# Normalised rows of routed tokens made by GpSimd instead of VectorE and ScalarE

### What is the reference?

```python
def moe(h, gate_w, w1, w2, w3):          # h has been normalised: rmsnorm(h, ln2_w)
    t = h.reshape(-1, hd)
    probs = jax.nn.softmax(t @ gate_w, axis=-1)
    topw, topi = jax.lax.top_k(probs, TOPK)                 # TOPK = 2 of E = 8 experts
    topw = topw / jnp.sum(topw, axis=-1, keepdims=True)
    combine = jnp.zeros((T, E), t.dtype).at[jnp.arange(T)[:, None], topi].add(topw)
    up = jnp.einsum('th,ehf->etf', t, w1)
    gated = jax.nn.relu(up) * jnp.einsum('th,ehf->etf', t, w3)
    down = jnp.einsum('etf,efh->eth', gated, w2)
    return jnp.einsum('eth,te->th', down, combine)

h = x + attention(rmsnorm(x, ln1_w), wq, wk, wv, wo)        # 32 heads over 8 key heads, causal
out = h + moe(rmsnorm(h, ln2_w), gate_w, w1, w2, w3)
x = x + layernorm(out)
```

### Which lines change?

GpSimd makes both copies of the normalised rows, in one operation for each of the four tiles: the row of z is read twice through a broadcast and multiplied by its scale. VectorE's four scalings and ScalarE's two copies go. GpSimd does it in pair 2 of an image, after the split of the weights and ahead of the split of k, and once more after the last pair. VectorE's wait for free rows moves to the beginning of `soften`, and its last Newton step signals the scale to GpSimd by a semaphore of its own.

```diff
--- before.py
+++ after.py
@@ -867,8 +867,8 @@
         route_step = sem("route_step")
         shifted = sem("shifted")
         odds_ready = sem("odds_ready")
-        rows_ready = sem("rows_ready")
-        rows_copied = sem("rows_copied")
+        scale_ready = sem("scale_ready")
+        rows_made = sem("rows_made")
         tokens_set = sem("tokens_set")
         member_ready = sem("member_ready")
         counted = sem("counted")
@@ -1245,11 +1245,6 @@
                 act.wait_ge(shifted, b)
                 act.activation(odds[:], odds[:], ACT.Exp).then_inc(odds_ready, 1)
 
-            def copy_rows(b, i):
-
-                act.wait_ge(rows_ready, b)
-                act.copy(t_rows[:, 2 * i:2 * i + 2, 1, 0:D], t_rows[:, 2 * i:2 * i + 2, 0, 0:D]).then_inc(rows_copied, 1)
-
             def take_zT(b, i):
 
                 act.wait_ge(z_turned, 2 * (b - 1) + i + 1)
@@ -1264,10 +1259,6 @@
                     if routes(b) and k == 2:
                         if (o, what) == (3, "mix"):
                             exponential_of_logits(b)
-                        if (o, what, j) == (4, "score", 1):
-                            copy_rows(b, 0)
-                        if (o, what, j) == (4, "mix", 3):
-                            copy_rows(b, 1)
                     if what == "turn" and n % 2:
                         at_least(act, turned_in_psum, t, 2 * TURNS, par * TURNS + n + 1)
                         act.copy(probsT[:, (n + 2 * par) % 4, :], ps[:, TURN + 1, :]).then_inc(turned_taken[1], 1)
@@ -1292,8 +1283,6 @@
                 act.wait_ge(z_turned, 2 * (B - 1) + u + 1)
                 act.copy(scales[:, u // 2, u % 2, 0:D], ps[:, SCORES + u, 0:D]).then_inc(zT_taken, 1)
             exponential_of_logits(B)
-            copy_rows(B, 0)
-            copy_rows(B, 1)
 
         @block.gpsimd
         def _(pool):
@@ -1378,13 +1367,21 @@
 
                 if g == 0:
                     pool.wait_ge(tokens_set, b)
-                    pool.wait_ge(rows_copied, 2 * b)
+                    pool.wait_ge(rows_made, b * TS)
                     pool.wait_ge(slots_ready, b)
                 for n in range(GROUPS[g], GROUPS[g + 1]):
                     i, c = n % TS, n // TS
                     pool.indirect_dma_start(dram["slot_rows"], bass.IndirectOffsetOnAxis(slots[:, c, i:i + 1], 0),
                                             t_rows[:, i, c, :], None).then_inc(scattered, 16)
                 pool.wait_ge(scattered, 16 * (TS * TOPK * (b - 1) + GROUPS[g + 1]))
+
+            def make_rows(b):
+
+                pool.wait_ge(scale_ready, b)
+                for i in range(TS):
+                    row = keep["z"][:, (b - 1) * TS + i, :].unsqueeze(1).to_broadcast([P, TOPK, D])
+                    pool.tensor_scalar(t_rows[:, i, :, 0:D], row, scale_bits[:].bitcast(F32)[:, i:i + 1], None, ALU.mult).then_inc(rows_made, 1)
+                pool.wait_ge(rows_made, b * TS)
 
             def free_rows(b):
 
@@ -1407,6 +1404,8 @@
                         scatter(b - 1, k + 1)
                     if k == 1 and b > 1:
                         free_rows(b - 1)
+                    if routes(b) and k == 2:
+                        make_rows(b)
                     split_k(t, 0, 12)
                     split_q(t, 0, 0, 15)
                     split_q(t, 0, 1, 18)
@@ -1421,6 +1420,7 @@
             over_pairs(pool, pair)
             free_rows(B - 1)
             set_tokens(B)
+            make_rows(B)
 
         @block.vector
         def _(dve):
@@ -1480,6 +1480,7 @@
             def soften(b):
 
                 scale = scale_bits[:].bitcast(F32)
+                dve.wait_ge(rows_free, b)
                 dve.wait_ge(z_measured, b * TS)
                 for i in range(TS):
                     last = dve.bn_aggr(z_moments[:, i, :], z_stats[:, i, :])
@@ -1494,13 +1495,18 @@
                 yield
                 link(dve.tensor_scalar(scale_bits[:], halved[:], -1.0, float(0x5f3759df), ALU.mult, ALU.add))
                 yield
-                for _ in range(3):
+                for n in range(3):
                     link(dve.tensor_tensor(newton[:], scale, scale, ALU.mult))
                     yield
                     link(dve.scalar_tensor_tensor(newton[:], newton[:], -0.5, mean_square[:], ALU.mult, ALU.mult))
                     yield
-                    link(dve.scalar_tensor_tensor(scale, newton[:], 1.5, scale, ALU.add, ALU.mult))
-                    yield
+                    last = dve.scalar_tensor_tensor(scale, newton[:], 1.5, scale, ALU.add, ALU.mult)
+                    if n < 2:
+                        link(last)
+                        yield
+                last.then_inc(scale_ready, 1)
+                dve.wait_ge(scale_ready, b)
+                yield
                 dve.wait_ge(logits_taken, 2 * b)
                 link(dve.tensor_tensor(logits[:], logits[:], scale.unsqueeze(2).to_broadcast([P, TS, E]), ALU.mult))
                 yield
@@ -1508,14 +1514,6 @@
                 yield
                 dve.tensor_tensor(odds[:], logits[:], largest_logit[:].unsqueeze(2).to_broadcast([P, TS, E]), ALU.subtract).then_inc(shifted, 1)
                 yield
-                dve.wait_ge(rows_free, b)
-                for i in range(TS):
-                    last = dve.tensor_scalar(t_rows[:, i, 0, 0:D], tile_of(b, i), scale[:, i:i + 1], None, ALU.mult)
-                    if i < TS - 1:
-                        yield
-                last.then_inc(rows_ready, 1)
-                yield
-
             def choose(b):
 
                 dve.wait_ge(odds_ready, b)
```

### Where does the old version spend its time?

How to read it: one execution, slowest core, us unless ns; L and a number is a source line. 1 busy time by engine, 2 the same in 40 slices (tenths; PEclk the granted TensorE clock), 3 DMA queues, 4 the chain that set the end, 5 groups by cost and what they waited for, 6 DMA issues and landing times. The chain is left out here.

```text
span 1384.3 us, 26325 instructions
## 1 busy us (share of the span) xinstructions
PE 1264.2 (91%) x8604; PEld 1049.2 (76%) x8604; DVE 866.7 (63%) x2350; ACT 840.0 (61%) x2155; POOL 694.9 (50%) x710
## 2 busy tenths in 40 slices
PE   6985999999999999999999999819999999999990
PEld 3664777777777777777777777619999999999990
DVE  4683555555567655487455686447777777777753
ACT  4554766666665666566666666326666666666753
POOL 4664776767666687766778667221222222211120
PEclk9997999999999999999999999959999999999995
DMA  9933111111111202111121201047766677666624
GB/s 286 287 86 102 48 39 40 39 52 35 40 55 34 64 25 65 40 55 40 43 64 27 77 17 36 28 153 236 213 206 197 204 212 211 209 201 198 200 43 129
DMA packets 130754, 149.99 MB, mean 108 GB/s; under 512 B 8176, under 2 KB 117088, under 8 KB 130656
## 3 DMA queue, kind: packets, MB, share of 16 engines
q1 hardware_dynamic: 122496, 138.52, 32.5%
q0 software_dynamic: 8160, 10.26, 4.3%
HBM read 116.62 MB, written 32.14 MB: 107 GB/s over the span
## 5 line engine op out<-in xcount | busy, mean ns | idle before, releaser
L1240 ACT ACTIVATE probs<-ps,shift 128x256 f32<-128x256 f32 (+3 forms) x512 | 267.1, 529 | 168.6 <-DVE shift L1437 163.2
L1437 DVE CUSTOM_DVE_ANT_0 ps<-ps,causal 128x256 f32<-128x256 f32 (+3 forms) x512 | 244.3, 511 | 176.2 <-PE ps L1070 153.5
L1972 POOL DMA_INDIRECT sum_rows<-result,token x46 | 71.9, 1564 | 284.8 <-ACT result L1929 277.8
L1864 PE MATMUL ps<-rowsT_high,w_high 128*128 128x256 f32 x736 | 210.9, 286 | 2.9 <-DVE rowsT_low L1999 1.8
L1864 PE MATMUL ps<-rowsT_high,w_low 128*128 128x256 f32 x736 | 208.5, 283 | 0.0
L1864 PE MATMUL ps<-rowsT_low,w_high 128*128 128x256 f32 x736 | 208.2, 283 | 0.0
L1069 PE MATMUL ps<-k_high,q_parts 128*128 128x256 f32 (+3 forms) x512 | 183.9, 372 | 17.1 <-ACT probs L1240 10.9
L1992 DVE TENSOR_TENSOR w_low<-w_raw,w_high 128x512 fp32r<-128x512 f32 x276 | 180.7, 684 | 14.1 <-ACT w_high L1907 14.1
L1155 PE MATMUL ps<-ident,probs 128*128 128x128 f32 x1280 | 183.5, 277 | 3.2 <-DVE probsT L1592 2.5
L1907 ACT CAST w_high<-w_raw 128x512 fp32r<-128x512 f32 x276 | 160.4, 616 | 25.7 <-PEq L1655 22.9
L1165 PE MATMUL ps<-probsT,v 128*64 128x256 f32 x1280 | 168.1, 390 | 2.8 <-DVE probsT L1592 2.1
(11 more groups left out here) (238 smaller groups left out, 2738.4 us busy)
## 6 DMA issues: line engine op xcount, KB each, us to landing
w_raw<-in_w SPq DMA_DIRECT2D x69, 1024.0 KB, 5.0
slot_rows<-zeros SPq DMA_DIRECT2D x10, 1677.0 KB, 19.8
scales<-row_scales SPq DMA_DIRECT2D x124, 128.0 KB, 3.2
wq_raw<-in_wq SPq DMA_DIRECT2D x31, 256.0 KB, 2.8
rows<-slot_rows SPq DMA_DIRECT2D x23, 258.0 KB, 4.7
wkv_raw<-in_wkv SPq DMA_DIRECT2D x15, 256.0 KB, 2.8
x<-in_x SPq DMA_DIRECT2D x4, 512.0 KB, 6.1
wo<-in_wo SPq DMA_DIRECT2D x1, 2048.0 KB, 11.7
```

Of the source, the lines that this page charges most:

```text
L1240: act.activation(probs[:, u % 2, h, 0:n], ps[:, SCORES + h, 0:n], ACT.Exp, bias=shift[:, u % 2, h:h + 1], scale=-1.0, accum_out=total[:, p ...
L1437: dve.tensor_tensor_reduce(bank, bank, causal[:, S - n:S], -float(HD) ** -0.5, -NEG, ALU.add, ALU.min, shift[:, u % 2, h:h + 1]).then_inc( ...
L1864: last = pe.matmul(ps[:, UP + m % 4, at:at + BLK], parts[x][a][:, par, c, m * P:(m + 1) * P], rowsT[b][:, par, c * BLK:(c + 1) * BLK], sta ...
```

### How fast was the old version?

| | us |
|---|---|
| time before, median of three runs | 1384.79 (1382.95 to 1385.48) |
| the profiled execution, its own time | 1386.14 |
| its span, first to last instruction | 1384.3 |
| TensorE busy | 1264.2 (91%) |
| VectorE busy | 866.7 (63%) |
| ScalarE busy | 840.0 (61%) |
| GpSimd busy | 694.9 (50%) |
| the pair from 405 to 454 us: TensorE, VectorE, ScalarE, GpSimd busy | 47.19, 38.88, 30.62, 33.21 |
| the stretch from 882 to 907 us, after the last pair, the same | 15.13, 13.55, 3.23, 1.61 |

### Faster or slower?

Run time stayed within half a per cent, down by 0.32%.

| | before | after |
|---|---|---|
| time, median | 1384.43 us (9 runs, 1382.95 to 1385.48) | 1379.8 us (9 runs, 1377.11 to 1382.01) |
| ratio to before | | 0.9968, 95% interval 0.9958 to 0.9979 |
| the profiled execution's own time, and its span | 1386.14, 1384.3 us | 1379.64, 1377.8 us |

The change makes the kernel 4.6 us faster by the medians and 4.4 us by the ratio; the interval is 2.9 to 5.8 us (0.21% to 0.42% of 1384.43). The two spans differ by 6.5 us, more than the times do, so one stretch of this pair of traces must differ for a reason that is not the change.

What follows compares the result with a forecast made beforehand. TensorE was taken to bound the attention. Three waits of 1.08 us removed save 3.2 us, less some tenths for contention: 3.0 us saved, giving 1381.8 us, with a range of 1379.0 to 1385.2.

Steps and rivals of the forecast that it cites:

- The main cause: Images 2 to 4, third pair: VectorE's three scalings delay the reciprocal, so TensorE's transpose waits 1.08 us; removing them ends this.
- The 2.13 us: Third pair of images 2 to 4: time VectorE's three scalings take just ahead of the reciprocal of the softmax totals.
- The copies: Attention: ScalarE's copies end no wait of TensorE, so removing them was given no saving.
- The size of the saving: Third pair of images 2 to 4: three TensorE waits for the reciprocal go, 3 x 1.08 = 3.2 us saved.
- GpSimd's new work: Between the splits of wq and k: four operations, each between 0.60 and 1.30 us, 2.4 to 5.2 us, fit 6.25 us idle.
- no split comes later: Attention, from the split of k on: GpSimd's added operations fit its idle 6.25 us, so they delay no split.
- some tenths for contention while experts are chosen: Choice of experts: contention with GpSimd's new work takes some tenths off the 3.2 us saved, leaving 3.0 us.
- After the last pair: VectorE's chain after the attention's pairs: 0.6 us saved against 0.5 to 2 us of GpSimd contention, taken as unchanged.

### Why was the prediction right in its direction and its cause, and where its steps missed?

The prediction was 1381.8 us, 3.0 us saved, and the kernel took 1379.8 us (ratio 0.9968, 0.9958 to 0.9979), inside the range of 1379.0 to 1385.2. The interval of the gain, 2.9 to 5.8 us, holds the 3.0 at its lower edge.

**The main cause.** Before the change VectorE did three scalings, 2.13 us, ahead of the sum and the reciprocal that TensorE's next transpose needs, in one pair of each of three images. TensorE, the limit of the attention, waited 1.08 us there (1.06 in the other two). The change takes the scalings away from that place. Shown from both sides: with the scalings only moved behind the transpose, still on VectorE and with nothing given to GpSimd, the kernel took 1380.04 us (ratio 0.9974 to the kernel before, 0.9963 to 0.9985); with GpSimd making the rows but VectorE doing its old scalings for nothing, it took 1386.14 us (1.0011, 1.0001 to 1.0022), with the waits back at 1.06 us. So the gain comes from what stands ahead of the reciprocal on VectorE, and not from which engine makes the rows.

The 2.13 us, which the prediction took as what the scalings take, are not their price alone. With almost nothing of GpSimd beside them the same three took 0.91 us; at their old place a GpSimd subtraction (1.36 us from 420.05 us) ran beside them. The difference of 1.22 us is as long as the 1.24 us that TensorE lost there (below). An estimate from these rows: without it the reciprocal would have been done at 420.84 us, ahead of the 420.96 us at which TensorE would have come for it (0.49 us behind the matmuls ahead). By this estimate the wait needed both, the scalings in line and GpSimd beside them. In every kernel that had the wait both were there; the scalings at their old place without GpSimd's subtraction were not run, so this part is argued and not shown.

**The copies.** The prediction said that ScalarE's copies end no wait of TensorE. Right: with these alone given to GpSimd the kernel took 1384.52 us, ratio 1.0000 (0.9991 to 1.0009).

**The size of the saving, mis-sized.** The prediction took 3 x 1.08 = 3.2 us from the waits in the rows. From the start of the matmuls ahead to the start of the transpose it was 422.20 - 420.47 = 1.73 us before and 418.70 - 418.21 = 0.49 us after, so a pair gains 1.24 us and three gain 3.7 us: the row of a wait counts from the modelled end of the matmul ahead, and pipelined matmuls need less than that. The kernel with the scalings only moved has the same 0.49 us. Of the 4.68 us that the attention of images 2 to 4 lost in the traces, 3.7 are this term, and 0.3 belong to it: the product behind the transpose started 0.13 us after it before and 0.03 after, in each of the three pairs. Another 0.4 lie in TensorE's waits shown as "issue", which sum to 2.6 us before and 2.2 after. These came out between 2.2 and 3.6 us in the five kernels whose GpSimd was not overloaded, in no order of the changes, and they are 1.4 of the 1.6 us by which the kernel with the moved scalings (3.6 us of them) was longer in the attention than the changed one. The last 0.3 us lie in one place of image 4 and are not explained. Against this sum the prediction set some tenths for contention while experts are chosen: VectorE's steps there did get slower (a cast of 0.17 us took 0.40 in the first image), but from the product behind the one transpose to the next transpose, across the choice, TensorE took 25.48 us before and after, so that term was nothing here. With the scalings kept as well it did cost 0.5 us, in one image of three.

The two rows before on which this rests, the matmuls ahead and GpSimd beside the scalings:

```profile
420.47 0.66 PE L1155 MATMUL ps<-ident,probs 128*128 128x128 f32 x4
...
420.05 1.36 POOL L1353 TENSOR_TENSOR q_parts<-q_raw,q_parts 64x512 fp32r<-64x512 f32 x1 [0.18 <-POOL q_parts L1351]
```

**GpSimd's new work, bounded too low.** The prediction put one operation between a cast's 0.60 us and a subtraction's 1.30 us. It takes 1.56 us, more than the subtraction with two inputs. Four take 6.21 us, not 2.4 to 5.2. That would have filled the idle 6.25 us by itself, and TensorE is also 1.24 us earlier now, so the step "no split comes later" was wrong: the splits of k and q start about 1.6 us later, counted from TensorE's transpose. That this cost nothing is due to room further on, which the prediction did not look for, and so is luck as far as the prediction goes. GpSimd and TensorE before the change, and then after it:

```profile
444.60 1.28 POOL L1353 TENSOR_TENSOR q_parts<-q_raw,q_parts 64x512 fp32r<-64x512 f32 x1 [0.18 <-POOL q_parts L1351]
...
448.44 0.40 PE L1069 MATMUL ps<-k_high,q_parts 128*128 128x512 f32 x1
```

```profile
442.57 1.28 POOL L1342 TENSOR_TENSOR q_parts<-q_raw,q_parts 64x512 fp32r<-64x512 f32 x1 [0.18 <-POOL q_parts L1340]
...
444.85 0.40 PE L1069 MATMUL ps<-k_high,q_parts 128*128 128x512 f32 x1
```

The last split of q ended at 445.88 us for a product that started at 448.44 us, 2.56 us of room; after it ends at 443.85 us for 444.85 us, 1.00 us of room. One more operation of 1.56 us would have been longer than that. With GpSimd making the rows twice over, 6.2 us more in each of three pairs, the kernel took 1402.03 us: the splits came late, TensorE waited 3.8 us in a pair, and its granted clock fell to 0.50 behind the wait.

**After the last pair, as predicted, unchanged.** The prediction set 0.6 us saved against 0.5 to 2 us of contention and called it even. From the last transpose to the slots it took 25.21 us before and 25.44 after, both with 8 us of it at a granted clock of 0.79. Both halves are to be seen in GpSimd's and VectorE's timeline after:

```profile
892.62 6.19 POOL L1383 TENSOR_SCALAR t_rows<-z,scale_bits 128x512 f32<-128x512 f32 x4 [15.68 <-DVE scale_bits L1503]
892.92 0.43 DVE L1515 TENSOR_TENSOR odds<-logits,largest_logit 128x32 f32<-128x32 f32 x1
893.64 0.18 DVE L1520 TENSOR_REDUCE odds_sum<-odds 128x4 f32<-128x32 f32 x1 [0.29 <-ACT odds L1246]
895.39 0.37 DVE L1534 CAST best_id<-best_at 128x8 f32<-128x8 uint32 x1
895.79 0.75 DVE L1538 TENSOR_TENSOR chosen<-expert_ids,best_id 128x32 f32<-128x32 f32 x2
```

The sum of the odds follows the exponential at once, where the scalings held it for 0.7 us after the exponential had ended. But beside GpSimd's 6.19 us the subtraction takes 0.43 us where it took 0.19, the cast 0.37 where it took 0.17, and the two comparisons 0.75 where they took 0.29: 0.9 us given back. The Trainium skill, "SBUF — State Buffer", section "Who interferes with whom", states that a VectorE operation with two inputs in SBUF contends with a GpSimd operation that reads SBUF, and that one in a mode of two ports shares a pair of ports with GpSimd, which the first to issue holds for its whole instruction. The traces agree in part: a four-element operation with two inputs took 2.22 us beside GpSimd's multiplication of 2.38 us before and 2.37 after, and three scalings took 2.13 us beside a subtraction of 1.36 us. They do not show it beside the making of the rows: GpSimd's first operation there runs from 892.62 to 894.18 us, and the subtraction that starts at 892.92 has ended at 893.35. The trace decides for this case: beside these operations VectorE lost tenths at a time and not their length.

### What carries over to other kernels?

Before moving work to another engine, look at what stands right behind it on its own engine: the gain here came from the place in line, and a change of the order of VectorE's steps alone brought 3.6 us by its ratio, where the whole change brought 4.4. Look also at what another engine does beside it: the same three scalings took 2.13 us there and 0.91 us elsewhere. Where an engine has idle time, check the next deadline behind it and not the length of the hole: GpSimd's 6.25 us were more than filled, and what was left of the room at the last split of q, 1.00 us, paid for it. The cost of an operation not yet in the trace is not bounded by its neighbours; leave a wider margin.

### What did the runs show of the hardware that was not expected?

- GpSimd's scaling by a value of each partition (512 elements a partition, the input read twice by a broadcast) takes 1.56 us, a copy of 512 elements 0.59 us, a subtraction of two inputs 1.28 us. Whether the broadcast or the operation costs this was not tried.
- A wait of TensorE shown as "issue" was a wait for GpSimd. Before the change, in the pair behind the changed one, at 497 us:

```profile
483.56 0.60 POOL L1336 CAST k_high<-k_raw 64x512 fp32r<-64x512 f32 x1 [3.44 <-DMA slot_rows<-t_rows,slots]
...
495.99 1.27 POOL L1353 TENSOR_TENSOR q_parts<-q_raw,q_parts 64x512 fp32r<-64x512 f32 x1 [0.18 <-POOL q_parts L1351]
...
497.36 0.47 PE L1069 MATMUL ps<-k_high,q_parts 128*128 128x512 f32 x1 [1.04 <-issue]
```

  The split ends at 497.26 us, and the product that the program lets wait for it starts at 497.36 us after 1.04 us of idleness put down to "issue". In all 20 such waits of the five kernels whose GpSimd was not overloaded, the product starts 0.09 to 0.11 us after the end of its split. GpSimd came to that split late because it had waited 3.44 us for the landing of its scatter. At this place the wait of TensorE is longer where that of GpSimd is: 0.41 us with 3.14 after the change, 0.46 with 3.14 with the scalings kept as well, 1.04 with 3.44 before, 1.34 with 3.73 with the scalings moved (there put down to ScalarE's q_raw), and 1.73 with 4.12 with the copies moved alone. So the landing is the likely reason why the sums of these waits vary from 2.2 to 3.6 us; it was not tried by itself, and there is one trace of each kernel.
- After the last pair the clock granted to TensorE was 0.79 over 8 us in the traces of three kernels (before, after, scalings later) and 1.00 in the other three. There 24 products take 7.13 us (before) or 5.45 us (scalings kept as well), and the stretch takes 25.2 to 25.4 or 23.8 us. The kernel after and the one with the scalings kept run the same instructions there, so these 1.4 us are not the change's; what sets them stayed open.
